# The attention mask written by ScalarE into PSUM in place of an identity matmul

### What is the reference?

```python
def local_attention(q, k, v):            # windows of 32 queries, 64 keys
    ...
    mask = (it < jb) | (it > jb + w) | (jb == -1)
    sim = jnp.einsum('bhwie,bhwje->bhwij', bq, bk2) * QK_SCALE
    sim = jnp.where(mask, -jnp.finfo(sim.dtype).max, sim)
    attn = jax.nn.softmax(sim, -1)
    out = jnp.einsum('bhwij,bhwje->bhwie', attn, bv2)
    return out.reshape(b, h, n, d)

for i in range(DEPTH):                   # DEPTH = 6
    x = attn_layer(shift_tokens(x), Wqkv[i], q_scale[i], k_scale[i], Wo[i]) + x
    x = ffn_layer(shift_tokens(x), ln_g[i], ln_b[i], W1[i], b1[i], W2[i], b2[i]) + x
```

### Which lines change?

ScalarE copies the float32 mask, broadcast over the eight heads, from SBUF into `SB_`, once the scores of the unit before have been read, for all units but the first. TensorE waits for that (`mask_done`) and accumulates the scores on it. The transposes of the results go to the bank `OB`, from which the results were just read, and ScalarE copies `oT` from there; the next results wait for that copy.

```diff
+                if 0 < m < N:
+                    act.wait_ge(sub_done, m)
+                    first = 0 if m % NT else 2 * WIN
+                    nc.scalar.activation(SB_.rearrange("p (h k) -> p h k", k=2 * WIN),
+                                         masks[:, first:first + 2 * WIN].unsqueeze(1).broadcast_to([P, HH, 2 * WIN]),
+                                         ACT.Copy).then_inc(mask_done, 1)
                 if n < N:
                     act.wait_ge(proj_done, n + 1)
...
                     nc.scalar.activation(oT[:, hf3 * HP:(hf3 + 1) * HP, j3 * P:(j3 + 1) * P],
-                                         SB_.rearrange("p (h t) -> p h t", t=P), ACT.Copy).then_inc(ot_copied, 1)
+                                         OB.rearrange("p (h t) -> p h t", t=P), ACT.Copy).then_inc(ot_copied, 1)
...
                     pe.wait_ge(o_done, m3 + 1)
-                    need(pe, sub_done, min(n - 1, N))
                     for h in range(HP):
-                        last = turn(SB_[:, h * P:(h + 1) * P], on[:, 2 * h:2 * h + 2, :].rearrange("p h d -> p (h d)"))
+                        last = turn(OB[:, h * P:(h + 1) * P], on[:, 2 * h:2 * h + 2, :].rearrange("p h d -> p (h d)"))
...
                     mj = m % NT
-                    need(pe, ot_copied, m - 1)
-                    mask = maskb[:, 0:2 * WIN] if mj else maskb[:, 2 * WIN:4 * WIN]
-                    nc.tensor.matmul(SB_.rearrange("p (h k) -> p h k", k=2 * WIN), identb[:],
-                                     mask.unsqueeze(1).broadcast_to([P, HH, 2 * WIN]), start=True, stop=False,
-                                     skip_group_check=True)
+                    if m == 0:
+                        nc.tensor.matmul(SB_.rearrange("p (h k) -> p h k", k=2 * WIN), identb[:],
+                                         maskb[:, 2 * WIN:4 * WIN].unsqueeze(1).broadcast_to([P, HH, 2 * WIN]),
+                                         start=True, stop=False, skip_group_check=True)
+                    need(pe, mask_done, m)
                     pe.wait_ge(kt_copied, 2 * m + 2)
                     pe.wait_ge(qt_copied, m + 1)
...
-                    need(pe, o_done, m2)
+                    need(pe, ot_copied, m2)
```

More of the change, by code:

```diff
@@ L239, in build @@
         kt_done, qt_done, kt_copied, qt_copied = sem("kt_done"), sem("qt_done"), sem("kt_copied"), sem("qt_copied")
+        mask_done = sem("mask_done")
         s_done, max_done, sub_done, exp_done = sem("s_done"), sem("max_done"), sem("sub_done"), sem("exp_done")
```

### What does the profiler show before the change?

The page is one execution under the profiler, slowest core; times in us unless marked ns, Lnnn a source line. Parts: engine busy times, 40 slices in busy tenths (PEclk is TensorE's granted clock), DMA queues, the critical chain, the costliest instruction groups (busy, mean ns, idle before and its releaser), DMA issues.

```text
span 4423.6 us, 108244 instructions
## 1 busy us (share of the span) xinstructions
PE 4035.3 (91%) x41611; PEld 2422.6 (55%) x41611; DVE 3644.5 (82%) x4816; ACT 2961.2 (67%) x4794; POOL 2827.3 (64%) x1239
## 2 busy tenths in 40 slices
PE   7888779999999999999999999999999999999995
PEld 3444445555555555555555555555555555555553
DVE  5565668888888888888888888888888888888885
ACT  4445456776767677777777767777676777767773
POOL 1000067777777777777777777777777777777772
PEclk9899989999999999999999999999999999999997
DMA  2000012222222222222222222222222222222221
GB/s 60 3 5 5 0 37 53 54 50 52 68 60 52 53 53 50 70 59 52 50 52 61 63 56 55 50 50 67 62 52 51 54 50 69 58 54 50 50 55 33
DMA packets 107722, 218.74 MB, mean 49 GB/s; under 512 B 34550, under 2 KB 51572, under 8 KB 107252
## 3 DMA queue, kind: packets, MB, share of 16 engines
q1 hardware_dynamic: 107252, 212.27, 20.6%
HBM read 21.33 MB, written 2.10 MB: 5 GB/s over the span
## 4 chain that ended last, share of the span: by engine, by line
issue 54%; POOL 44%; PE 1%; ACT 1%; DVE 0%; POOLq 0%; DVEq 0%; ACTq 0%
POOL heads_qk L394 19%; POOL rn L405 13%; POOL cl L402 10%; POOL frs L387 1%; PE banks L1067 0%; POOLq L119 0%; PE banks L1120 0%; ACT heads_qk L527 0%; PE banks L1132 0%; ACT kT L546 0%; POOL tab L378 0%; DVE heads_qk L750 0%; DVE heads_qk L762 0%; ACT qT L549 0%; PE banks L1192 0%
## 5 line engine op out<-in xcount | busy, mean ns | idle before, releaser
L394 POOL TENSOR_TENSOR heads_qk<-heads_qk,tab 128x1024 f32<-128x1024 f32 x384 | 916.1, 2386 | 801.6 <-ACT heads_qk L524 800.8
L405 POOL TENSOR_TENSOR rn<-cl,neghalf 128x16 f32<-128x16 f32 x384 | 1362.1, 3547 | 32.0
L1067 PE MATMUL banks<-wqkv,stream 128*128 128x512 f32 x1536 | 739.3, 604 | 1.6 <-ACT stream L465 1.3
L524 ACT ACTIVATE heads_qk<-banks 128x1024 f32<-128x1024 f32 x384 | 393.1, 1024 | 404.9 <-PE banks L1067 402.9
L746 DVE TENSOR_REDUCE ss<-heads_qk 128x16 f32<-128x1024 f32 x384 | 464.2, 1209 | 236.4 <-ACT heads_qk L527 234.0
L546 ACT ACTIVATE kT<-banks 64x512 f32<-64x512 f32 x768 | 454.5, 592 | 213.1 <-PE banks L889 203.8
L789 DVE TENSOR_TENSOR qkr<-heads_qk,rn 128x1024 f32<-128x1024 f32 x384 | 481.6, 1254 | 109.8 <-POOL rn L405 109.8
L511 ACT ACTIVATE pr<-sm 128x512 f32<-128x512 f32 x384 | 242.0, 630 | 445.5 <-DVE sm L774 445.0
L750 DVE TENSOR_TENSOR heads_qk<-heads_qk,tab 128x1024 f32<-128x1024 f32 x384 | 534.8, 1393 | 0.0
L1120 PE MATMUL banks<-kT,qT 128*32 128x128 f32 x12288 | 415.9, 275 | 112.2 <-ACT qT L549 93.8
L1120 PEld LDWEIGHTS banks<-kT,qT 128*32 128x32 f32 x12288 | 323.9, 109 | 339.9 <-ACT kT L546 339.9
(11 more groups left out here) (135 smaller groups left out, 7244.9 us busy)
## 6 DMA issues: line engine op xcount, KB each, us to landing
qv<-p_vwin SPq DMA_DIRECT2D x1344, 128.0 KB, 2.4
qv<-p_vwin SPq DMA_DIRECT2D x192, 64.0 KB, 2.0
wqkv<-in_L_ffn_Wqkv_dram SPq DMA_DIRECT2D x12, 768.0 KB, 5.1
wo<-in_L_ffn_Wo_dram SPq DMA_DIRECT2D x6, 512.0 KB, 4.0
xin<-in_L_attn_x_dram SPq DMA_DIRECT2D x8, 256.0 KB, 2.8
w<-in_L_ffn_W_dram SPq DMA_DIRECT2D x6, 341.0 KB, 3.4
out_dram<-y SPq DMA_DIRECT2D x4, 256.0 KB, 2.3
out_dram<-xin SPq DMA_DIRECT2D x4, 256.0 KB, 2.3
```

What stands on the lines that cost most here:

```text
L394: pool.tensor_tensor(qs_.rearrange("p (a h) d -> p a h d", a=2), raw.rearrange("p (a h) d -> p a h d", a=2), tab[:, l % 2, 2 * j + 1, :].r ...
L405: pool.tensor_tensor(rn[:], cl[:], neghalf[:], ALU.pow).then_inc(rn_done, 1)
L1067: last = nc.tensor.matmul(QK[:, i, :], stream[:, batch(b, at, P)], wqkv[:, i * INNER + hf * 512:i * INNER + hf * 512 + 512], start=True, s ...
```

### What were the times without the change?

| | before |
|---|---|
| median time | 4421.65 us |
| profiled execution, its time | 4425.4 us |
| its span | 4423.6 us |
| granted TensorE clock, mean | 0.984 |
| TensorE matmul busy (PE) | 4035.3 us, 91% |
| VectorE busy (DVE) | 3644.5 us, 82% |
| ScalarE busy (ACT) | 2961.2 us, 67% |
| GpSimd busy (POOL) | 2827.3 us, 64% |
| mask matmul, one (mean, 1000 to 4200 us) | 379 ns |

### What did the forecast say?

The prediction took TensorE as the apparent limit, with ScalarE the path in each iteration's last step. To 4421.65 us it added 24 us for the write there and nothing for the other terms: 4445 us, between 4427 and 4457.

### Faster or slower?

Change in run time: +0.47%.

The changed kernel takes 4445.04 us (median of five runs, 4443.88 to 4448.10), against 4421.65 us before: 1.0047 times as long, 95% interval 1.0033 to 1.0060. The profiled execution took 4443.88 us, its span was 4442.0 us.

A forecast was written before the change was run, and what follows sets the result against it.

The forecast's parts named there:

- the mask matmul's removal would bring nothing: Before the scores on TensorE: the mask matmul runs while TensorE waits for ScalarE's qT copy, so removing it gains nothing.
- the write would fit into ScalarE's idle time in the other seven steps: ScalarE, between exponential and raw copy: the write fits into the idle time there, 0.74 in the step shown.
- the results' transposes could change bank at no cost: Copy to oT: it ends about 3.5 us ahead of the next results, so the new wait costs nothing.
- the last step of each iteration would pay for the write: ScalarE between gelus and raw copy, no gap: the write adds about 0.5 per iteration, 48 x 0.5 = 24 us.
- The strongest rival: Six steps with feed-forward work: if qT copies do not gate scores, 127 us back, about 4319 us; faster given 0.09.

### Why was the prediction right, and where its terms were off?

The kernel became slower because ScalarE's write of the mask stands, in the last step of each iteration, in a chain of ScalarE that has no gap (gelus, raw copy, square, oT copy, gelu, table load, exponential, copies of the turned k and q) and that TensorE waits for. With the mask of those 47 steps back on TensorE, and all else as changed, the layers took 3742.54 us, against 3742.51 before and 3767.30 changed; with ScalarE's write in those 47 steps alone they took 3767.03.

- That the mask matmul's removal would bring nothing was right. In the steps read the scores start 0.14 to 0.15 after the copy of qT ends, with the mask matmul and without it. TensorE's busy time fell by 82 us, and its idle time before the scores rose from 112.2 to 194.5 us. The mean of 379 ns that the profile gave to each mask matmul was work inside a wait. The wait was hard to see, since the modelled end of that matmul, 0.38 after its start, covered most of the 0.44 up to the scores.
- That the write would fit into ScalarE's idle time in the other seven steps was right: 336 such writes left the layers' time as it was, within 0.1 us.
- That the results' transposes could change bank at no cost was right: that alone gave 3742.72 us.
- That the last step of each iteration would pay for the write was right, and its term, 48 x 0.5 = 24 us, was mis-sized. The raw copy did move by 0.51, but 0.17 of it was won back three instructions later, where a gelu had waited for its matmul. The exponential came 0.34 later, and the step grew by 0.348 (10.864 to 11.212), in 47 iterations, for the exponential stands behind the projection's copies only from the second iteration on: 47 x 0.348 = 16.4 us.
- A term was missing. TensorE's wait for the exponential in that step grew from 1.85 to 2.19 in most iterations, and in six of the 47 its granted clock fell to its lower level (0.51 in the stretch shown), at 1.2 to 1.4 us each, 7.6 us in all. Four transposes that nobody reads, put into that wait, left the ScalarE delay and took the falls away: 3759.70 us.
- So 16.4 + 7.6 = 24.0 of the 24.8 us that the layers lost; the other 0.8 us is spread over the steps in hundredths and is not explained. That the total came out as forecast, 4445.04 against 4445, owes something to chance: a term taken too large and one left out made up for each other. The total also carries the first attention, whose end moved by up to 10 us between traces and which the change does not touch: with ScalarE's write in the last steps alone the layers lost 24.5 us, but the median time was only 18.7 above that of the kernel before on the same chip (4445.06, and 4426.34).
- The strongest rival, 0.44 gained in each of the six steps with feed-forward work and a time of about 4319, would have needed scores that start when TensorE is free. In the kernel before none did: all 384 started 0.14 to 0.15 after the qT copy ended.

The write's price on ScalarE can also be had from a page. The Trainium skill, "ScalarE: Activation LUTs", section "What ACT_TABLE_LOAD costs", gives 186 ns plus 0.833 ns per element for an activation with constant scale and bias, and an overlap of about 93 ns back to back; by that an estimate for 512 elements is 186 + 427 - 93 = 520 ns. The trace agrees: the raw copy starts 0.52 after the mask (2530.49 to 2531.01); after a qT copy, of the same size but out of PSUM, the next copy starts 0.49 later (2525.85 to 2526.34). What the page can't give is the 0.17 of slack further down the chain.

### What carries over to other kernels?

Before moving an instruction off a busy engine, look at what the next instruction on that engine waits for: if it starts at the same small distance after another engine's event whether there is work before it or not, that work is free where it is, as the mask matmul was here. Then look at the new place in every kind of step, not at the average idle time: ScalarE had over a microsecond idle before the raw copy on average, and none in the one step of eight that mattered. A delay on a chain is to be followed to its end, since slack on the way takes part of it back, and a longer wait of TensorE can cost clock on top.

### What did the runs show of the hardware?

The clock's behaviour was not expected. The upper level was lost in six of 47 iterations of the changed kernel, and in six when ScalarE wrote the mask in the last steps alone; the TensorE wait there was 2.18 to 2.19 us in eleven of these twelve. In the twelfth the time off was in two parts, 0.80 and 1.17, because the normalised q and k came late as well. In the other four kernels, where the same wait was at most 1.75 in one and 1.85 in three, the level was never lost in the layers. But the wait does not decide alone: 37 of the changed kernel's 42 iterations with 2.18 to 2.19 kept the clock, and why these and not others was not tried. In the changed kernel the scores took 1.31 to 1.94 instead of 1.08 where the clock had fallen, and the step lost 1.2 to 1.4 us; in the case shown the clock was back at 0.99 in the next stretch.

The Trainium skill, "TensorE: Matmul & The Clock Gate", section "Part 1: The HAM clock gate (the "warmup" mystery)", says that the array's clock is gated to half by a monitor of how busy it has lately been, and that there are two levels. The trace agrees with the two levels: 1.00, then 0.51, then 0.99 in the stretches shown.
